# A depthwise convolution in 28 products of 64x32, in two halves that exchange channels

## The diff under test

The convolution has no 128x128 products any more. A product takes 64 partitions (half of the patch's 16 rows) to 32 outputs (four rows); six such tiles of the band are not empty for each shift and channel, and four more bring the halo, 28 in all. In the first half of a step (`turn` 0) the upper partitions serve channel 0 and the lower ones channel 1; in the second half they exchange channels. The second half waits until the first is done (`half_done`). The halo's patch and weights are laid out anew for it, with one weight table for both channels and six edge loads instead of nine.

In PE's step `weights` comes first, then the first half, then the second job if the step has one, then the second half. ScalarE copies in the same order, `weights` and then the second job, and reads both channels afterwards, once the whole convolution is done.

```diff
-            def conv(i, k):
+            def conv(i, k, turn):
                 par, c = k % 2, 2 * (k % CHUNK)
                 w, hw = wm[k // CHUNK % 2], wh[k // CHUNK % 2]
-                pe.wait_ge(s_ready, n(i))
-                pe.wait_ge(sq_done, n(i - 2))
-                for ch in range(2):
-                    lane = slice(16 * ch, 16 * ch + 16)
-                    to = ps_conv[par][:, ch, :]
-                    for s in range(2):
-                        pe.matmul(to, w[:, c + ch, P * s:P * (s + 1)], s0[par][:, s:NCB + s, lane], start=(s == 0), stop=False,
-                                  skip_group_check=True)
-                for end in range(2):
-                    for ch in range(2):
-                        rows, to = 64 * (ch ^ end), 96 * end
-                        last = pe.matmul(ps_conv[par][to:to + 32, ch, :], hw[rows:rows + 64, c + ch, :],
-                                         s1[par][rows:rows + 64, :, 16 * ch:16 * ch + 16], start=False, stop=True,
-                                         skip_group_check=True)
-                        if end == 1:
-                            last.then_inc(conv_done, 1)
+                if turn == 0:
+                    pe.wait_ge(s_ready, n(i))
+                    pe.wait_ge(sq_done, n(i - 2))
+                else:
+                    pe.wait_ge(half_done, i + 1)
+                def tile(ch, half, m, lhs, rhs, first):
+
+                    return pe.matmul(ps_conv[par][32 * m:32 * m + 32, ch, :], lhs[64 * half:64 * half + 64, :],
+                                     rhs[64 * half:64 * half + 64, :, 16 * ch:16 * ch + 16], start=first, stop=True,
+                                     skip_group_check=True)
+
+                def inside(s, ch, half, m, first=False):
+                    at = P * s + 32 * m
+                    return tile(ch, half, m, w[:, c + ch, at:at + 32], s0[par][:, s:NCB + s, :], first)
+
+                def halo(ch, end, first=False):
+                    return tile(ch, 1 - end, 3 * end, hw[:, c + ch, :], s1[par][:, :, :], first)
+
+
+                for s in range(2):
+                    for m in range(3):
+                        inside(s, turn, 0, m, first=(turn == 0 and s == 0))
+                        last = inside(s, 1 - turn, 1, m + 1, first=(turn == 0 and s == 0))
+                    if s == 0:
+                        halo(turn, 1, first=(turn == 0))
+                        halo(1 - turn, 0, first=(turn == 0))
+                last.then_inc(conv_done if turn else half_done, 1)
...
+                if ahead or k < PS - CHUNK:
+                    weights(m, chunk, k % CHUNK, job)
+                conv(i, k, 0)
                 if extra_job(k, ahead):
                     if k % CHUNK == HALO_AT:
-                        halo_weights(m, chunk, job)
+                        halo_weights(m, chunk, job + 1)
                     else:
-                        select(b + 1, STAGE_A[k], job)
-                    job += 1
-                conv(i, k)
-                if ahead or k < PS - CHUNK:
-                    weights(m, chunk, k % CHUNK, job)
+                        select(b + 1, STAGE_A[k], job + 1)
+                conv(i, k, 1)
...
+                if ahead or k < PS - CHUNK:
+                    keep_weights(chunk, k % CHUNK, job)
                 if extra_job(k, ahead):
                     if k % CHUNK == HALO_AT:
-                        keep_halo(chunk, job)
+                        keep_halo(chunk, job + 1)
                     else:
-                        keep_selected(b + 1, STAGE_A[k], job)
-                    job += 1
+                        keep_selected(b + 1, STAGE_A[k], job + 1)
                 read_conv(b, k, 0)
-                if ahead or k < PS - CHUNK:
-                    keep_weights(chunk, k % CHUNK, job)
                 read_conv(b, k, 1)
```

More of the change, by code:

```diff
@@ L83, in constants @@
                         shift[56 * part + 8 * dy + c, orow, 8 * row + c] = bf
-    shifth = np.zeros((KG, 4, 2, P), np.uint16)
+    shifth = np.zeros((KG, 4, P), np.uint16)
     for slot in range(4):
-        for ch in range(2):
-            for end in range(2):
[L88 to L94, removed]
+        for end in range(2):
+            orow = 12 * end + slot
+            for q in range(2):
+                for r, row in enumerate(HALO_ROWS[end][q]):
+                    if row is not None and 0 <= row - orow + PAD < TAPS:
+                        for c in range(16):
+                            at = 64 * (1 - end) + 32 * q + 16 * r + c
+                            shifth[16 * (row - orow + PAD) + c, slot, at] = bf
     i, k = np.arange(8), np.arange(8)[:, None]
@@ L148, in build @@
         shift = sb("shift", [KG, 16 * P], BF16)
-        shifth = sb("shifth", [KG, 4 * 2 * P], BF16)
+        shifth = sb("shifth", [KG, 4 * P], BF16)
         dct = sb("dct", [P, 64])
@@ L199, in build @@
         s_ready = sem("s_ready")
+        half_done = sem("half_done")
         conv_done = sem("conv_done")
@@ L275, in load_halo @@
                     top = src[:, first:first + 15 * STRIP, :].rearrange("d (a r) w -> a d (r w)", r=STRIP)
-                    at = 64 * ch + 32 * q + 16 * ch + 1
+                    at = 64 + 32 * q + 16 * ch + 1
                     engine.dma_start(ht[par][at:at + 15, :, 0:(2 - q) * W], top[:, :, 0:(2 - q) * W]).then_inc(h_in[par], 16)
@@ L279, in load_halo @@
                     low = src[:, first:first + 15 * STRIP, :].rearrange("d (a r) w -> a d (r w)", r=STRIP)
-                    at = 64 - 64 * ch + 32 * q + 16 * ch
+                    at = 32 * q + 16 * ch
                     engine.dma_start(ht[par][at:at + 15, :, 0:(2 - q) * W], low[:, :, 2 * q * W:(q + 2) * W])\
@@ L285, in load_edges @@
             by_row = x_pair[4 * m:4 * m + 4, :, :].rearrange("d (c h) w -> h c d w", h=H)
-            for row, at, r in ((3, 0, 0), (2, 0, 1), (1, 32, 0)):
-                engine.dma_start(ht[par][at:at + 81:80, :, r * W:(r + 1) * W], by_row[row]).then_inc(edge_in[par], 16)
-            for row, q, r in ((254, 0, 0), (253, 0, 1), (252, 1, 0)):
-                for ch in range(2):
[L290 to L294, removed]
+            for row, at, r in ((3, 64, 0), (2, 64, 1), (1, 96, 0), (254, 15, 0), (253, 15, 1), (252, 47, 0)):
+                engine.dma_start(ht[par][at:at + 17:16, :, r * W:(r + 1) * W], by_row[row]).then_inc(edge_in[par], 16)
+        NX, NHALO, NEDGE, NOUT = 4, 8, 6, 4
         PARAMS = 4
@@ L421, in _ @@
         def _(pe):
-            pe.sem_inc(conv_done, 2 * OFF)
+            pe.sem_inc(conv_done, OFF)
             pe.sem_inc(x_done, 2 * OFF)
@@ L472, in halo_weights @@
                 pe.wait_ge(gen_read, max(bank_read(job), 1 + min(job, 7)))
-                to = bank(job).rearrange("p (g k s o) -> p k s g o", k=2, s=4, o=8)
+                to = bank(job).rearrange("p (c s o) -> p s c o", s=4, o=8)
                 at = m % 2 * (3 * 8 * C)
                 for slot in range(4):
[L476 to L481, removed]
+                    lhs = shifth[:, slot * P:(slot + 1) * P]
+                    for part in range(3):
+                        rhs = gh[:, at + part * 8 * C:at + (part + 1) * 8 * C].rearrange("p (c o) -> p c o", o=8)
+                        last = pe.matmul(to[:, slot, :, :], lhs, rhs[:, 16 * chunk:16 * chunk + 16, :],
+                                         start=(part == 0), stop=(part == 2))
@@ L608, in read_conv @@
                 i, sums = PS * b + k, mom[k // 2 % 2]
-                act.wait_ge(conv_done, cn(i, ch))
+                act.wait_ge(conv_done, n(i))
                 if ch == 0:
@@ L814, in patches @@
                 par, u, src, hsrc = k % 2, k % 2, xt[k // 2 % 2], ht[k // 4 % 2]
-                dve.wait_ge(conv_done, cn(i - 2, 1))
+                dve.wait_ge(conv_done, n(i - 2))
                 if u == 0:
```

## The computation

```python
def _L0_conv_ref(x, w1, b1, w2, b2):
    pooled = jnp.mean(x, axis=(2, 3))
    hdn = jax.nn.gelu(pooled @ w1 + b1, approximate=False)
    weights = jax.nn.sigmoid(hdn @ w2 + b2).reshape(b * c, 1, K, K)
    xp = jnp.pad(x, ((0, 0), (0, 0), (PAD, PAD), (PAD, PAD)), mode='reflect')
    ...
    out = jax.lax.conv_general_dilated(xp, weights, ..., feature_group_count=b * c)

def _L1_conv_ref(x, q_table, is_encoder):
    ...
    X = jnp.einsum('ij,ncpjqk,lk->ncpiql', D, xb, D)
    X = jnp.round(X / q)
    X = jnp.clip(X, -2 ** (BIT - 1), 2 ** (BIT - 1) - 1)

x = x + _L0_conv_ref(_gn(x), ...)      # _gn: 32 groups of 2 channels
x = x + _L1_conv_ref(_gn(x), q_table, 1)
```

## The kernel as it stood

| What | Value |
|---|---|
| PE, VectorE, ScalarE, GpSimd busy | 93%, 78%, 73%, 69% of the span |
| DMA engines busy, moved | 90.5%, 912.08 MB |
| whole-array products (L493) | x4096, 612 ns each, 1918.9 us busy |
| tiled halo products (L498) | x4096, 601 ns each, 543.9 us busy |
| ScalarE: read of a channel, square, quantization, copy of weights | 688, 688, 1210, 590 ns each |
| GpSimd: three casts and an add | 612, 611, 612 and 2358 ns each |
| GpSimd's two products for the weight network, once an image | 2864 and 2354 ns |
| chain that ended last | GpSimd 55%, VectorE 19%, ScalarE 12%, PE 7% |

### Profiler output for the unedited kernel

One profiled execution on the slowest core, in us unless ns is written; L12 is line 12 of the kernel. 1 busy time (PEld: TensorE's weight loads), 2 busy tenths in 40 slices (PEclk: granted clock), 3 DMA queues, 4 the chain that ended last, 5 costly groups with the idle time before them and its releaser, 6 DMA issues.

```text
span 3643.4 us, 59408 instructions
## 1 busy us (share of the span) xinstructions
PE 3373.7 (93%) x17536; PEld 1296.0 (36%) x17536; DVE 2850.1 (78%) x5621; ACT 2653.2 (73%) x6432; POOL 2523.9 (69%) x4147
## 2 busy tenths in 40 slices
PE   1699999999999999999999999999999999999996
PEld 1333333333333333333333333333333333333332
DVE  5887888888888788888888888788888888766664
ACT  0577777777778777777777778777777777778775
POOL 0377776777677677776777677677777777677776
PEclk9999999999999999999999999999999999999998
DMA  9899999999999999999999999999999999977775
GB/s 294 245 252 266 257 260 262 260 259 262 261 256 260 263 255 269 255 260 261 261 260 260 261 261 262 260 254 267 255 260 263 257 265 258 261 199 185 191 185 128
DMA packets 324840, 912.08 MB, mean 250 GB/s; under 512 B 59782, under 2 KB 96646, under 8 KB 324503
## 3 DMA queue, kind: packets, MB, share of 16 engines
q1 hardware_dynamic: 318260, 902.52, 90.5%
q10 hardware_dynamic: 6259, 5.77, 0.7%
HBM read 639.63 MB, written 268.44 MB: 249 GB/s over the span
## 4 chain that ended last, share of the span: by engine, by line
POOL 55%; DVE 19%; ACT 12%; PE 7%; issue 4%; POOLq 0%
POOL v L391 27%; POOL xf L389 7%; POOL xf L388 7%; DVE ot L860 7%; ACT xq L644 7%; POOL xf L386 7%; PE ps_conv L493 5%; DVE vr L841 2%; ACT v L615 2%; DVE bias L850 1%; DVE s L821 1%; PE ps_conv L498 1%; POOL ex L374 1%; DVE s L827 1%; DVE sc L847 1%
## 5 line engine op out<-in xcount | busy, mean ns | idle before, releaser
L493 PE MATMUL ps_conv<-s,wm 128*128 128x512 f32 x4096 | 1918.9, 612 | 80.1 <-DVE s L828 76.2
L391 POOL TENSOR_TENSOR v<-v,xf 128x1024 f32<-128x1024 f32 x512 | 1207.2, 2358 | 41.5
L493 PEld LDWEIGHTS ps_conv<-s,wm 128*128 128x128 f32 x4096 | 749.1, 193 | 1116.6 <-issue 902.4
L615 ACT ACTIVATE v<-ps_conv,c 128x512 f32<-128x512 f32 x1024 | 704.3, 688 | 600.2 <-PE ps_conv L498 578.4
L860 DVE STREAM_TRANSPOSE ot<-v 128x1024 f32<-128x1024 f32 x512 | 633.2, 1237 | 506.8 <-POOL v L391 506.6
L386 POOL CAST xf<-xq 128x512 f32<-128x512 int8 x512 | 313.6, 612 | 888.4 <-ACT xq L644 888.0
L644 ACT ACTIVATE xq<-ps_x,bias,sc 128x1024 int8<-128x1024 f32 x512 | 619.3, 1210 | 245.7 <-DVE bias L850 241.5
L623 ACT ACTIVATE squares<-ps_conv,c 128x512 bf16<-128x512 f32 x1024 | 693.5, 688 | 0.0
L735 DVE BATCH_NORM_STATS2 st<-xs 128x6 f32<-128x512 f32 x968 | 602.5, 664 | 28.7 <-DMA xs<-in_x 28.4
L821 DVE STREAM_TRANSPOSE s<-xt 128x992 f32<-128x992 f32 x512 | 610.0, 1191 | 8.1 <-PE ps_conv L498 7.5
L519 PE MATMUL ps_x<-v,dct 64*64 64x512 f32 x4096 | 558.7, 615 | 49.0 <-ACT xq L644 49.0
(11 more groups left out here) (117 smaller groups left out, 2097.6 us busy)
## 6 DMA issues: line engine op xcount, KB each, us to landing
out<-ot SPq DMA_DIRECT2D x1024, 256.0 KB, 6.8
xt<-in_x SPq DMA_DIRECT2D x1016, 256.0 KB, 4.9
xs<-in_x SPq DMA_DIRECT2D x242, 1024.0 KB, 8.6
ht<-in_x SPq DMA_DIRECT2D x504, 120.0 KB, 8.6
ht<-in_x SPq DMA_DIRECT2D x504, 60.0 KB, 8.7
ot<-in_x SPq DMA_DIRECT2D x14, 1024.0 KB, 8.4
ht<-in_x SPq DMA_DIRECT2D x756, 4.0 KB
ht<-in_x SPq DMA_DIRECT2D x378, 8.0 KB
```

The costliest lines, as they stand in the source:

```text
L391: nc.gpsimd.tensor_tensor(v[i % 4][:, :, :], v[i % 4][:, :, :], xf[:, :, :], ALU.add)\
L493: pe.matmul(to, w[:, c + ch, P * s:P * (s + 1)], s0[par][:, s:NCB + s, lane], start=(s == 0), stop=False, skip_group_check=True)
L615: nc.scalar.activation(v[k % 4][:, ch, :], ps_conv[k % 2][:, ch, :], ACT.Identity, bias=c0[:, at:at + 1], accum_out=sums[:, 0, k % 2, ch:c ...
```

## Expected

It took GpSimd's loop, about 219 us per batch, as the bound, leaving some 45 us winnable; selection stalls cost 45 us and halo steps give back perhaps half: 3668 us, range 3605 to 3740.

## Timing with the edit

Slower: a run takes 5.7% more time than it did.

The changed kernel takes 3855.24 us, the median of 3 runs (3853.51 to 3856.62), against 3648.17 us: a ratio of 1.0568, 95% interval 1.0544 to 1.0592. It is slower by 207 us. The profiled execution took 3853.51 us; its span is 3851.4 us.

A forecast was written before the change was run, and what follows sets the result against it.

The forecast's parts named there:

- the loop: Chain through GpSimd's adds, reshaping and bias, without convolution: 13.35 us per two channel pairs, about 219 us per batch of 32 steps.
- a shorter convolution is worth nearly nothing here: PE's convolution lies mostly off the GpSimd chain, so a faster one can win only some 45 us in all.
- the time of the tiled convolution: PE's convolution with eight tiles at once: two halves some 3.9 us against 4.60, 0.6 to 0.7 us less per step.
- step 1: Halo steps: PE stalls near 3 us for ScalarE to empty the bank, hidden where the loop is longer.
- half of the loss given back: Halo steps: they give back perhaps half of the 45 us that the selection steps cost in all.
- 95 us of start: Whole span: some 95 us of start taken off, the rest over 16 batches being about 221.7 us each.
- the 219 that the forecast gave the loop: GpSimd, per batch: 16 rounds, 213.6 us, plus 5.2 us of its own part of the weight network.
- step 2: PE's clock: the prediction has no term for it; it counts the halo stop only as a stall near 3 us.
- the selection steps: Seven consecutive steps, stall not hidden: 14.6 to 15.2 us per two steps against 13.93, about 3 us per batch, 45 in all.

## Looking back

### Why the prediction was right about the loop and wrong about the price

The forecast was a little slower, 3668 us with 3605 to 3740 as its range; measured were 3855.24 us.

**The main cause.** All jobs go through one PSUM bank. The change put the weights' job first and the second job in the middle of the convolution: the halo's job in steps 3, 11, 19 and 27 of an image, a selection in steps 20 to 26. So the second job waits until ScalarE has copied the weights, and ScalarE, in its program's order, copies them only after all of the previous step's work, its squares and its quantization. In 11 steps of 32 PE stopped with half a convolution done: 342.9 us of idleness in front of second jobs (200.5 for the halo's, 142.4 for the selections). In the halo steps the work behind a long stop then ran at half the clock. With the order of the jobs put back and the tiled products kept, the kernel took 3670.8 us; with the copy alone moved ahead of the quantization, 3669.58 us; with the new order on the old whole-array products, 4004.89 us. The order and ScalarE's place for one copy are the loss, not the 28 products.

**Right: a shorter convolution is worth nearly nothing here.** The forecast said that a loop through quantization, both of GpSimd's adds, VectorE's reshaping and the bias takes 13.35 us for two steps and holds no convolution. A round is the time from one even group's quantization to the next even group's, two steps later. After the change the rounds without a second job took 13.37 to 13.40 us (13.36 before), with a convolution 0.7 us shorter. PE's 93% of before was no sign that PE set the pace.

**Right: the time of the tiled convolution.** The forecast was some 3.9 us; it took 3.91 us (4.60 before). The Trainium skill's TensorEngine Tiling (Array Packing), section Tiling Modes, says that 64x32 gives eight tiles and that tiles run in parallel. The trace agrees: eight instructions start within 0.05 us.

**Wrong step 1: a stop in the halo steps that the loop hides, and half of the loss given back.** The forecast put the stop in a halo step at nearly 3 us and was right (200.5 us over 63 waits, 3.2 on average). It held it hidden where the loop is longer, and let the halo steps give back half of what the selections cost. They gave nothing back: the rounds with the first three halo jobs of an image lost 1.68, 2.48 and 3.74 us, 7.9 us to an image (the third also holds the first selection, some 1.75 us of it). The wait by itself was nearly hidden, as forecast: with products of zero weights filling it and the clock at 1.00, the first two of these rounds took 0.38 us more than before at that clock. What was not hidden is the work behind the stop, at a lower clock: ScalarE's next reading, the following quantization and the statistics all stand behind the second half of the convolution. The last halo job of an image, after 1.70 us of idleness, also cost 0.38 us.

Nor was there much to give back. The forecast took 95 us of start off the span and held some 45 us winnable by a shorter convolution. But the first quantization starts 151.6 us into the span, and the images of before already took 217.9 to 219.5 us each, the 219 that the forecast gave the loop.

**Wrong step 2: the clock was left out.** After a stop of 4.07 us in one halo step, the granted clock was 0.50 until the second half was over, and from the halo's job to the transform it took 4.97 us; after stops of 1.70 us it took 2.64. Keeping PE busy with products of zero weights during the first three stops of an image made the kernel 72.6 us faster, 3782.67 us. Where the clock then stayed at 1.00, the three rounds were 1.56, 2.10 and 1.98 us shorter, 5.6 of the 13.5 us that an image lost. The Trainium skill's TensorE: Matmul & The Clock Gate, section HAM oscillation, describes waits between pieces of work after which the array starts each piece at the low rate. The trace agrees (0.50 behind the stop, 1.00 in ordinary stretches).

**Mis-sized: the selection steps.** The forecast added their chain up to 14.6 to 15.2 us per two steps, and 15.11 us was measured. But it set that against 13.93 us read from one stretch of PE's timeline, and the quantizations show 13.36 us there. The loss is 1.75 us a round, 5.25 us an image in three rounds, and about as much as one of them again in the round that the first selection shares with the third halo job: some 7 us an image, 105 us over 15 images, where 45 were forecast. The chain of waits in a selection round (start, us, what), before and after:

```profile
2024.67 1.21 ACT xq L644
...
2033.47 2.37 POOL v L391
...
2035.86 1.25 DVE ot L860
...
2038.03 1.21 ACT xq L644
```

```profile
2139.24 1.10 ACT xq L649
...
2142.43 2.38 POOL v L386
...
2145.00 1.10 ACT xq L649
2146.09 1.34 ACT squares L628 x4
2147.43 0.50 ACT wm L604
...
2148.06 0.62 PE ps_gen L450 x8
2148.69 1.93 PE ps_conv L488 x28
...
2150.64 1.45 ACT v L620 x4
...
2154.36 1.10 ACT xq L649
```

From one quantization of an even group to the next, 2139.24 to 2154.36, the chain now goes through the copy of the weights, the selection and half a convolution. Before, none of the three stood in it. The forecast had the chain pass all three twice; in the first of the two steps it runs through GpSimd's add, which ends at 2144.81, while ScalarE's own way through copy, selection and readings ends at 2145.00. The two ways are about equally long there, so the sum came out.

**Open.** Two variants, with the old order or with the early copy, stay 0.6% above the kernel before (24.6 and 23.4 us). With the old order, most of it lies in one round of the image, in which PE idles 2.20 and 1.39 us beside the weight network and then runs a convolution at a clock of 0.57. With the early copy, about half lies in the round of the third halo job, which took 14.5 to 14.6 us in the images where its clock was 0.88 and 13.5 at 1.00. Both are read from the traces, and no run tested them.

### What to carry to other kernels

Before a faster operation is bought with a new order of jobs, follow the loop that sets the period: here 0.7 us less per step on an engine 93% busy was worth nothing, since the loop of 13.36 us for two steps did not pass through it. When jobs share one buffer, a job put in the middle of a longer operation makes that operation wait for whoever empties the buffer, at the place where the emptying engine's program has it; moving that one copy gave back 185.7 of 207 us. A wait that the loop hides can still cost, through the clock of the work behind it. And take the two sides of a difference from the same loop, not one of them from a neighbour engine's timeline.

### What the runs showed of the hardware

- Idleness cost more than its length. The halo's 12 small products took 0.84 us behind 1.70 us of idleness and 1.46 us behind 4.07 us, and the half convolution after them was slowed as well, at a granted clock of 0.50.
- Work without use can pay: 24 products by zero weights in each of three steps of an image made the kernel 72.6 us faster, since they ran where PE would have waited.
- A faster PE can lose its own gain: with the tiled products in the old order, the idle time beside the weight network grew from 2.1 to 3.5 us in one round of an image, and in one image it was followed by a convolution of 6.5 us instead of 3.9, at a granted clock of 0.57.
- A lower clock costs only where PE's work holds something up: with the old order, one round without a second job (round 14 of an image) ran at a mean clock of 0.87 in 9 images of 15 and at 1.00 in 6, and took 13.37 to 13.40 us in all.
